# Input loads of the spectral multiply issued at other points, and a final stage whose output rows trail by two groups

### What does this kernel compute?

```python
# x: (128, 64, 64, 3); M1 = M2 = 16, WIDTH = 64, LAYERS = 4
h = jnp.einsum('bhwi,ic->bhwc', x, fc0_w) + fc0_b
h = h.transpose(0, 3, 1, 2)
for l in range(LAYERS):
    sc = _spectral_conv(h, w1r[l] + 1j * w1i[l], w2r[l] + 1j * w2i[l])   # rfft2, einsum on 32 x 16 modes, irfft2
    pw = jnp.einsum('bihw,oi->bohw', h, pw_w[l]) + pw_b[l][None, :, None, None]
    y = sc + pw
    y = (y - mean) * jax.lax.rsqrt(var + EPS) * gamma + beta             # over batch, rows and columns
    h = jax.nn.gelu(y, approximate=False)
h = h.transpose(0, 2, 3, 1)
h = jax.nn.gelu(h @ fc1_w + fc1_b, approximate=False)                    # 64 -> 128
out = (h @ fc2_w + fc2_b).squeeze(-1)                                    # 128 -> 1
```

### Which lines change?

In layer 0 the load of the next-but-one input spectra is issued after step 0 of each four instead of after step 3. In layers 1 to 3 the first four chunks of spectra get buffers of their own (two of them in a weight buffer, `bw1`), chunk 2 is loaded in the last slots of the forward transform and chunk 3 right after its last store; VectorE copies the chunks from the same places as ScalarE (its lines, alike, are left out); two chunks of the next four are issued before weight load 3, which now waits until the first four chunks are copied. In the final stage the output rows are formed two groups behind instead of one, the gelu results have eight slots instead of four, and the gelu ahead of fc1 is done in quarters of 1024 columns, placed after pieces 0, 2, 4 and 6 instead of halves after pieces 2 and 4.

```diff
@@ -224,7 +224,7 @@
         c_y, c_of, c_gt, c_o = [c_y0, c_y1], [c_of0, c_of1], [c_gt0, c_gt1], [c_o0, c_o1]
 
         f_y0 = a_y0
-        f_y1, f_x0, f_x1, f_g = area(0, HW, HW, HW, 8 * BANK)
+        f_y1, f_x0, f_x1, f_g = area(0, HW, HW, HW, 16 * BANK)
         f_r0, f_r1 = sb("f_r0", [128, BANK]), sb("f_r1", [128, BANK])
         f_x = [f_x0, f_x1]
         f_r = [f_r0, f_r1]
@@ -271,6 +271,8 @@
 
         b_w_early = sb("b_w_early", [128, 4096])
         b_w = [b_w_early[:, :], stats_ax[:, 0:4096], bw0, bw1]
+        x_part = tok.rearrange("p w q t -> p (w q t)")
+        b_raw = [x_part[:, 0:2048], x_part[:, 2048:4096], bw1[:, 0:2048], bw1[:, 2048:4096]]
 
         ps = ctx.enter_context(nc.psum_tensor("ps", [128, 8, BANK], F32))
 
@@ -299,6 +301,7 @@
         a_st = dma_sem("a_st", 1, 32)
 
         b_ld = dma_sem("b_ld", 1, 0)
+        b_le = [sem(f"b_le{q}", 16) for q in range(2)]
         b_wl = dma_sem("b_wl", 2, 0, bufs=4)
         b_wn = sem("b_wn", 2, 0)
         b_mm = sem("b_mm", 4, 28, "tensor")
@@ -332,7 +335,7 @@
         n_act = sem("n_act", 1)
         n_table = sem("n_table", 1)
 
-        f_h = sem("f_h", 2)
+        f_h = sem("f_h", 4)
         f_wide = sem("f_wide", 1)
         f_hid = [sem(f"f_hid{b}", 8, 16, "tensor") for b in range(2)]
         f_gelu = sem("f_gelu", 8, 8, "scalar")
@@ -356,7 +359,6 @@
         STEP_CREDIT = 1
         XT = 4
         assert B * 64 == 2 * HW
-        x_part = tok.rearrange("p w q t -> p (w q t)")
 
         def a_base(layer):
 
@@ -481,14 +483,18 @@
 
                     sp.wait_ge(*b_mm.at(xbase + 2 * k - 7))
                     sp.sem_inc(sp_turns, 1)
+                    if buf == 3:
+                        for copied in (z_ev, z_ea):
+                            sp.wait_ge(*copied.at(xbase + 3))
+                            sp.sem_inc(sp_turns, 1)
                     wv = b_w[buf].rearrange("p (x r n) -> p x r n", x=2, r=2)
                     sp.dma_start(wv[0:64, :, 0], w_pairs["wr"][layer, k]).then_inc(b_wl.sems[buf], 16)
                     sp.dma_start(wv[0:64, :, 1], w_pairs["wi"][layer, k]).then_inc(b_wl.sems[buf], 16)
 
-                def load_chunk(k, q):
+                def load_chunk(k, q, behind=2):
                     g = 4 * k + q
                     for copied in (z_ev, z_ea):
-                        sp.wait_ge(*copied.at(xbase + g - 2))
+                        sp.wait_ge(*copied.at(xbase + g - behind))
                         sp.sem_inc(sp_turns, 1)
                     buf = q % 2
                     sp.dma_start(x_part[:, 2048 * buf:2048 * buf + 2048], chunks[k, q]).then_inc(b_ld.sems[buf], 16)
@@ -522,13 +528,18 @@
                     with sp.Fori(0, NP // 2 - 2) as j:
                         a_slot(2 * j + 1, 1, True)
                         a_slot(2 * j + 2, 0, True)
-                    stored_by(NP // 2 - 1)
-                    load_chunk(0, 0)
-                    load_chunk(0, 1)
+                    def load_early(q):
+                        stored_by(NP // 4 * (q + 1) - 1)
+                        arrived = b_ld.sems[q] if q < 2 else b_le[q - 2].sem
+                        sp.dma_start(b_raw[q], chunks[0, q]).then_inc(arrived, 16)
+                    load_early(0)
+                    load_early(1)
                     a_slot(NP - 3, 1, True)
                     a_slot(NP - 2, 0, False)
+                    load_early(2)
                     a_slot(NP - 1, 1, False)
                     a_slot(NP, 0, False)
+                    load_early(3)
 
                 def store(x, buf):
                     sp.wait_ge(*b_ea.at(xbase + x))
@@ -538,13 +549,9 @@
                     sp.dma_start(prod_w[x], b_o[buf][0:B, :].rearrange("p (g n) -> p g n", g=2)).then_inc(b_st.sems[buf], 16)
                 if func is ACT.Gelu:
                     load_w(2, 2)
+                    load_chunk(1, 0, 4)
+                    load_chunk(1, 1, 4)
                     load_w(3, 3)
-                    stored_by(3 * NP // 4 - 1)
-                    load_chunk(0, 2)
-                    stored_by(NP - 1)
-                    load_chunk(0, 3)
-                    load_chunk(1, 0)
-                    load_chunk(1, 1)
                 else:
                     for k in range(4):
                         load_w(k, k)
@@ -557,7 +564,7 @@
                             load_w(4 * j + v // 2 + 4, v // 2)
                         if func is ACT.Gelu:
                             load_chunk(2 * j + (v + 6) // 4, (v + 2) % 4)
-                        elif v % 4 == 3:
+                        elif v % 4 == 0:
                             for g in range(4):
                                 sp.wait_ge(*z_mm[g].at(2 * j + v // 4))
                                 sp.sem_inc(sp_turns, 1)
@@ -901,14 +908,14 @@
                             px = 2048 * (n % 2) + 512 * (n // 2)
                             for b in range(2):
                                 pe.matmul(ps[:, 2 * (n % 3) + b, :], fc1[HALF[b], :], f_x[buf][HALF[b], px:px + BANK], start=True, stop=True).then_inc(f_hid[b].sem, 1)
-                    if (prev and k == 0) or (cur and k > 0):
-                        t0, m = (it - 1, 3) if k == 0 else (it, k - 1)
+                    if (prev and k < 2) or (cur and k > 1):
+                        t0, m = (it - 1, k + 2) if k < 2 else (it, k - 2)
                         pe.wait_ge(*f_gelu.at(t0, 2 * m + 2))
                         pe.wait_ge(*f_rowe.at(t0, m - 1))
                         for n in (2 * m, 2 * m + 1):
                             for b in range(2):
                                 j = 2 * (n % 2) + b
-                                o = (n % 4) * 2 * BANK + b * BANK
+                                o = n * 2 * BANK + b * BANK
                                 mm = pe.matmul(ps[32 * j:32 * j + 32, 6 + m % 2, :], fc2_wide[:, :], f_g[:, o:o + BANK], start=True, stop=True)
                         mm.then_inc(f_row.sem, 1)
             pe.wait_ge(*f_wide.at(0))
@@ -1338,10 +1345,9 @@
                 act.activation(b_d[buf].rearrange("p (m g q b) -> p g q m b", g=4, q=4, b=8)[:, 2:4, r],
                                ps[:, 6:8, :].rearrange("p g (b m) -> p g m b", b=8), ACT.Copy).then_inc(z_ea.sem, 1)
 
-            def chunk_copy(turn, buf, q):
-                act.wait_ge(*b_ld.of(turn, q % 2))
+            def chunk_copy(raw, buf, q):
                 act.activation(b_d[buf].rearrange("p (m q e b) -> p e q m b", q=4, e=2, b=16)[:, 1, q], 
-                                   x_part[:, 2048 * (q % 2):2048 * (q % 2) + 2048].rearrange("p (e b m) -> p e m b", e=2, b=16)[:, 1], ACT.Copy).then_inc(z_ea.sem, 1)
+                                   raw.rearrange("p (e b m) -> p e m b", e=2, b=16)[:, 1], ACT.Copy).then_inc(z_ea.sem, 1)
 
             def b_evac(x, u, bank):
                 ov = b_o[u].rearrange("p (g r y o) -> p g y r o", g=2, r=2, o=C)
@@ -1362,15 +1368,21 @@
                 if func is ACT.Gelu:
                     act.wait_ge(*a_t1.at(first + NP - 1))
                     for q in range(4):
-                        chunk_copy((layer - 1) * NX + q, 0, q)
+                        if q < 2:
+                            act.wait_ge(*b_ld.of((layer - 1) * (NX - 2) + q, q))
+                        else:
+                            act.wait_ge(*b_le[q - 2].at(layer - 1))
+                        chunk_copy(b_raw[q], 0, q)
                     with act.Fori(0, NX // 8 - 1) as j:
                         for v in range(8):
                             b_evac(xbase + 8 * j + v, v % 2, 4 * (v % 2))
-                            chunk_copy((layer - 1) * NX + 8 * j + v + 4, 1 - v // 4, v % 4)
+                            act.wait_ge(*b_ld.of((layer - 1) * (NX - 2) + 8 * j + v + 2, v % 2))
+                            chunk_copy(b_raw[v % 2], 1 - v // 4, v % 4)
                     for v in range(8):
                         b_evac(xbase + NX - 8 + v, v % 2, 4 * (v % 2))
                         if v < 4:
-                            chunk_copy((layer - 1) * NX + NX - 4 + v, 1, v)
+                            act.wait_ge(*b_ld.of((layer - 1) * (NX - 2) + NX - 6 + v, v % 2))
+                            chunk_copy(b_raw[v % 2], 1, v)
                 else:
                     for r in range(4):
                         x_evac(0, 0, r)
@@ -1411,12 +1423,12 @@
             layer_loop(act, one)
 
             act.wait_ge(*n_dve.at(LAYERS))
-            def halves(it, buf, h):
+            def quarters(it, buf, h):
                 if h == 0:
                     act.wait_ge(*a_ld.of(a_base(LAYERS) + it, buf))
                     for b in range(2):
                         act.wait_ge(*f_hid[b].at(it - 2))
-                px = slice(2048 * h, 2048 * h + 2048)
+                px = slice(1024 * h, 1024 * h + 1024)
                 act.activation(f_x[buf][:, px], f_y[buf][:, px], ACT.Gelu, bias=norm[:, 1:2], scale=norm[:, 0:1]).then_inc(f_h.sem, 1)
 
             def turn(it, buf, nxt):
@@ -1424,13 +1436,13 @@
```

(29 more changed lines are left out.)

### What does the profiler show before the change?

How to read it: one execution, slowest core, us unless ns; L and a number is a source line. 1 busy time by engine, 2 the same in 40 slices (tenths; PEclk the granted TensorE clock), 3 DMA queues, 4 the chain that set the end, 5 groups by cost and what they waited for, 6 DMA issues and landing times.

```text
span 7523.2 us, 324467 instructions
## 1 busy us (share of the span) xinstructions
PE 5966.5 (79%) x141357; PEld 3713.8 (49%) x141357; DVE 5038.2 (67%) x7560; ACT 4478.9 (60%) x4373; POOL 523.1 (7%) x271
## 2 busy tenths in 40 slices
PE   5699978856888778757888788658888788877777
PEld 3577744345666533355666434456665222224444
DVE  3377789955888799846888799648888322224444
ACT  2266655534777655445777655437777899974444
POOL 3300000032000000040000000230000000000000
PEclk8899999988999999979999999879999999998888
DMA  7577789998999999898999999899999544430000
GB/s 195 178 273 275 275 307 315 312 301 313 386 385 380 351 317 313 287 337 335 382 383 388 328 313 314 288 318 378 380 382 379 189 158 157 157 113 5 4 4 4
DMA packets 483675, 2042.48 MB, mean 271 GB/s; under 512 B 64912, under 2 KB 262416, under 8 KB 380176
## 3 DMA queue, kind: packets, MB, share of 16 engines
q1 hardware_dynamic: 483472, 2039.61, 74.9%
HBM read 1261.45 MB, written 775.95 MB: 271 GB/s over the span
## 4 chain that ended last, share of the span: by engine, by line
PE 48%; DMA 22%; ACT 11%; issue 11%; DVE 6%; POOL 2%; ACTq 1%; SPq 1%; DVEq 0%; POOLq 0%
DMA arena<-field 14%; PE ps L732 10%; PE ps L716 8%; PE ps L832 7%; DMA tok<-spectra 7%; PE ps L825 6%; PE ps L903 3%; ACT arena L1399 3%; DVE arena L1707 3%; PE ps L849 3%; ACT arena L1420 3%; ACT arena L1429 2%; PE ps L814 2%; PE ps L912 2%; ACT arena L1312 2%
## 5 line engine op out<-in xcount | busy, mean ns | idle before, releaser
L1399 ACT ACTIVATE arena<-ps,small 128x1024 f32<-128x1024 f32 x1024 | 1081.8, 1107 | 573.3 <-PE ps L832 522.9
L1319 ACT ACTIVATE arena<-arena,norm 128x1024 f32<-128x1024 f32 x784 | 909.4, 1232 | 739.5 <-DMA arena<-field 715.2
L1772 DVE BATCH_NORM_STATS2 stats_ax<-arena 128x6 f32<-128x512 f32 x2048 | 1261.4, 677 | 128.4 <-ACT arena L1399 122.0
L1312 ACT ACTIVATE arena<-arena,norm 128x1024 f32<-128x1024 f32 x768 | 909.6, 1234 | 461.9 <-DMA arena<-field 461.7
L832 PEld LDWEIGHTS ps<-cst,arena 32*64 32x64 f32 x65536 | 796.6, 133 | 452.2 <-issue 400.5
L825 PE MATMUL ps<-arena,pw 64*64 64x512 f32 x6144 | 810.2, 633 | 246.8 <-ACT arena L1399 242.2
L1693 DVE STREAM_TRANSPOSE arena<-arena 128x1024 f32<-128x1024 f32 x784 | 905.9, 1224 | 38.4 <-ACT arena L1319 38.4
L832 PE MATMUL ps<-cst,arena 32*64 32x64 f32 x65536 | 845.1, 235 | 50.3 <-issue 50.3
L716 PE MATMUL ps<-arena,cst 64*32 64x512 f32 x6272 | 598.6, 593 | 312.2 <-DVE arena L1707 312.2
L732 PE MATMUL ps<-arena,cst 32*32 32x256 f32 x25088 | 760.1, 383 | 51.9 <-issue 28.5
L1782 DVE COPY arena<-ps 128x512 f32<-128x512 f32 x1024 | 634.1, 679 | 144.8 <-PE ps L861 144.6
(11 more groups left out here) (347 smaller groups left out, 6188.9 us busy)
## 6 DMA issues: line engine op xcount, KB each, us to landing
arena<-field SPq DMA_DIRECT2D x448, 2048.0 KB, 9.4
field<-arena SPq DMA_DIRECT2D x256, 2048.0 KB, 12.4
products<-arena SPq DMA_DIRECT2D x128, 1024.0 KB, 8.9
arena<-products SPq DMA_DIRECT2D x256, 512.0 KB, 12.6
spectra<-arena SPq DMA_DIRECT2D x192, 512.0 KB, 4.0
tok<-spectra SPq DMA_DIRECT2D x96, 1024.0 KB, 12.2
arena<-in_wr SPq DMA_DIRECT2D x32, 512.0 KB, 10.6
arena<-in_wi SPq DMA_DIRECT2D x32, 512.0 KB, 12.3
```

The costliest lines, as they stand in the source:

```text
L1312: act.activation(v, v, func, bias=norm[:, 1:2], scale=norm[:, 0:1]).then_inc(s_h.sem, 1)
L1319: act.activation(a_x[buf][:, cols], a_y[buf][:, cols], func, bias=norm[:, 1:2], scale=norm[:, 0:1]).then_inc(a_h.sem, 1)
L1399: act.activation(c_o[1 - buf][:, o:o + 2 * BANK], ps[:, bank:bank + 2, :].rearrange("p a b -> p (a b)"), ACT.Identity, bias=layer_bias).th ...
L1772: dve.bn_stats(stats[:, 8 - 8 * buf + n, :], c_o[1 - buf][:, n * BANK:(n + 1) * BANK]).then_inc(c_bn.sem, 1)
```

### How fast was the old version?

| what | value |
|---|---|
| time, median of 3 (lowest to highest) | 7513.01 us (7508.83 to 7516.77) |
| the profiled execution, its own time | 7525.12 us |
| its span in the profile | 7523.2 us |
| TensorE busy | 5966.5 us (79%) |
| VectorE busy | 5038.2 us (67%) |
| ScalarE busy | 4478.9 us (60%) |
| DMA queue, share of 16 engines | 74.9% |

### Faster or slower?

Faster: a run takes 1.5% less time than it did.

| what | before | after |
|---|---|---|
| time, median of 4 (lowest to highest) | 7514.89 us (7508.83 to 7520.77) | 7402.57 us (7385.37 to 7417.29) |
| span of the profiled execution | 7523.2 us | 7383.6 us |

The ratio is 0.985, with a 95% interval of 0.9827 to 0.9873: 112 us less. The prediction was 7388 us with a range of 7335 to 7430, so the measured time lies in it. The profiled execution after is the fastest of its four, and the one before (7525.12 us) was slower than all four of its kernel's timed ones, so the two spans differ by 139.6 us and not by 112; the table of stages is read with that in mind.

The account below looks back on a forecast made before the run. ScalarE and TensorE together were taken to pace the final stage, input-spectra waits to hold layer 0, and DMA to bind later multiplies; about 60, 50 and 15 us gave 7513 - 125 = 7388 us, 8 times in 10 between 7335 and 7430.

Parts of the forecast that it names:

- a term that was much too large: Final stage: a turn falls from 13.55 to 12.6 us, giving back about 60 us over 64 turns.
- two that were too small: Layer 0's waits for input spectra, 50 us; earlier starts of the later multiplies, 15 us in three layers.
- The slow way that was named: Final stage: field loads have 14 us instead of 21; if late, turns take 14.9 us, 7534 us total; chance of slower 0.02.
- 8 us of each wait can be taken before the DMA engines bind: Layer 0: of each 8.96 us TensorE wait for input spectra, roughly 8 us is recoverable; six waits give 50 us.
- ScalarE's instructions of 1024 columns follow each other about 1.0 us apart, so twelve make 12.0 us: Final stage: ScalarE's work per turn is 12.0 us, and TensorE's, 88% of 13.55, is as much.
- The boundary stall: Final stage: TensorE starts a turn only after the fourth quarter, leaving an estimated 0.6 us idle per turn.
- Two groups behind, that wait is gone.: Final stage: later output rows remove the gelu wait behind ScalarE's idle 0.46 and 0.86 us per turn.
- bound by DMA, which keeps perhaps 5 us: Later multiplies: each starts about 9 us earlier, but DMA keeps perhaps 5 us; 15 us gained in three layers.

### Why was the prediction right in its sum and wrong in its parts?

The measured time lies 14.6 us above the forecast (7402.6 against 7388 us). That it is so near is luck: a term that was much too large stood beside two that were too small. By stages the forecast was 60 us from the final stage, 50 from layer 0 and 15 from the entries of the later multiplies; the traces show 24, 64 and 32, 121 us beside the 112 us of the timed runs. The slow way that was named, a load arriving late for the quarters (7534 us), did not come about: in the final stage ScalarE waits 36.9 us for fc1 and for no load.

**The main cause: layer 0's input spectra, issued three steps sooner.** With the place of that load alone changed the kernel took 7451.2 us against 7514.9, 64 us of the 112. The mechanism was called rightly: TensorE had waited 8.96 us for that load once per four steps, 53.3 us in six waits, and after the change it waited for it not once. The size fell short at the step "8 us of each wait can be taken before the DMA engines bind", six of which make 48 us and were put at 50. The DMA engines came close to binding, with a DMA share of 0.92 over the stage against 0.68, and 0.98 between 100 and 200 us, but TensorE became the limit, busy for 155 of 167 us and with no wait for a load left. And one term was missing: the pauses had cost clock as well. The same 1248 matmuls took 166.4 us at a granted clock of 0.86 and 154.9 us at 0.97, 11.5 us more to gain; right behind one such wait the granted clock was 0.50.

**The final stage was oversized at the step "ScalarE's instructions of 1024 columns follow each other about 1.0 us apart, so twelve make 12.0 us".** That is the pace of the pieces, which read PSUM. The quarters read SBUF and the instruction behind one starts 1.13 us after it, where a half of 2048 had taken 1.99; four quarters are 4.52 us where two halves were 3.98, 0.54 us a turn and 35 us over 64 turns, which is nearly the whole miss of 36. Rows for it were on the page before, the normalisation of 128x1024 out of SBUF in the layers (L1319), of the same form as a quarter, and a copy with bias out of PSUM (L1399):

```profile
L1319 ACT ACTIVATE arena<-arena,norm 128x1024 f32<-128x1024 f32 x784 | 909.4, 1232 | 739.5 <-DMA arena<-field 715.2
L1399 ACT ACTIVATE arena<-ps,small 128x1024 f32<-128x1024 f32 x1024 | 1081.8, 1107 | 573.3 <-PE ps L832 522.9
```

Their means differ by 125 ns, but not through the source memory alone: a quarter also takes a scale for each partition beside its bias (`scale=norm[:, 0:1]`), a piece a bias alone. Rows of 128x512 in the attention block of the kernel before tell the two apart (a copy, a square, and a relu with bias):

```profile
L1460 ACT ACTIVATE arena<-ps 128x512 f32<-128x512 f32 x8 | 4.8, 598 | 24.5 <-PE ps L933 24.5
L1448 ACT ACTIVATE arena<-arena 128x512 f32<-128x512 f32 x8 | 5.0, 629 | 17.9 <-DVE arena L1841 17.9
L1589 ACT ACTIVATE arena<-ps,vecs 128x512 f32<-128x512 f32 x8 | 5.5, 688 | 27.2 <-PE ps L1177 27.2
```

Out of SBUF instead of PSUM costs 31 ns there, one operand for each partition 90 ns; together 121 ns, close to the 125. No run changed one of them alone. The Trainium skill, "ScalarE: Activation LUTs", section "Rules for kernel authors", budgets about 0.3 us for an instruction with its bias as a [128,1] operand and 0.83 ns for each element: by it 1024 columns take an estimated 1.15 us and 2048 columns 2.0 us. Start to start, the traces show 1.13 and 1.99 for the quarter and the half, close to that, and 1.0 us for a piece, below it although the piece has the form that the budget names; as the profile shows them, each overlapping the next, they last 1.24, 2.09 and 1.11 us.

**The boundary stall was right.** The forecast of 0.6 us idle per turn, because a turn starts only when the fourth quarter is done, was met by 0.54 us in the trace (0.67 us by the starts: 13.19 us a turn, less the 12.52 of four quarters and eight pieces). What it did not see is that a second holder stands behind this one. With each fc1 piece waiting only for the quarter that it reads, the stage fell from 840.5 to 830.5 us and no further; piece 1 then waited 1.00 us for the gelu of piece 7, whose pair of PSUM banks it takes over after two pieces instead of three.

**The reason for the final stage's gain was wrong: "Two groups behind, that wait is gone."** The wait of the output rows did go, and it was worth nothing. With rows two behind and eight slots, but halves as before, the stage took 865.7 us against 864.7 before, the turn 13.55 us in both; TensorE waited ahead of fc1 instead (106.4 us, where it had waited 105.5 ahead of the rows). With quarters and the rows one group behind it took 840.4 us, all that the change gives. So the quarters are the cause of the gain; why they are is read from the timelines and was not tried by itself. With halves ScalarE takes six pieces in a row between its second half and the next turn's first one, 1.0 us apart, while TensorE makes one in 1.5 us (12 us for eight, with the rows) and has room for three, at a turn's start for two; a quarter after every second piece brings both nearer to the same pace. Whether it is the smaller size or the even places in the turn was not tried apart. The Trainium skill, "Perfetto Trace Analysis", section "Optimizing Scalar/DVE Operations", says that breaking up instructions may let work complete sooner where ScalarE isn't saturated but causes bubbles (idle stretches) on other engines; here ScalarE was 90% busy, and the split cost 35 us of it, start to start, and the stage still fell by 24.

**The entries of the later multiplies: "bound by DMA, which keeps perhaps 5 us" was wrong.** TensorE's pause ahead of the multiply fell by 11 to 12 us in each of three layers and the multiply behind it stayed at 222 us (221.4 before). With the earlier chunk loads alone the pauses were 13.1 to 13.6 us and the multiplies 222.3 to 223.3. The DMA engines are nearly full there, but that doesn't fix the end of the multiply: from the end of the forward transform to the last product of layer 1 the DMA share was 0.95 of 246 us before and 0.97 of 236 us after, which leaves 12 us idle before and 7 after; and 320 GB/s over 246 us are 78.7 MB, 329 over 236 us 77.6 MB, so about 1.1 MB, chunk 2, no longer moves in this stretch but within the forward transform. In busy time of the queue it is 234 less 229, 5 us. Five us less idle and five less of work are, within the rounding, the 9.5 us kept in this layer. How the gain divides between the buffers of their own and the new order of the loads was not tried. Timed alone this part gave 20.5 us (15 to 29), less than the 30 of its stages, and that difference isn't explained beyond the spread of the runs.

### What carries over to other kernels?

Take an instruction's price from a row with the same size, the same source memory and the same operands; two forms of one operation on one engine differed by 13% here, which over 256 instructions took more than half of an expected gain. When a wait in an engine's program order is removed, ask what holds the engine once it is gone: in this loop of two engines, both nearly full, the wait that was taken away came back at another place, and splitting and spreading the work of one of them raised the pace. A late load is worth more than its wait where the pause also lowers TensorE's clock.

### What did the runs show that was not expected?

The matmuls of layer 0 ran 7% faster in sum (154.9 against 166.4 us for the same 1248) once the pauses of about 9 us were gone. Splitting one 2048-column activation out of SBUF in two costs 0.27 us (2 x 1.13 against 1.99). One operand for each partition costs ScalarE about 90 ns an instruction (688 against 598), three times what reading SBUF instead of PSUM does (629 against 598). An untouched stage, the inverse transform of layer 3, differs by up to 12 us between traces, 788 to 800 us, at granted clocks of 0.96 to 0.97; that is half the size of the final stage's gain, so that one profiled execution's span is a poor measure of such effects and the length of the stage itself a better one.
